# Layer a of a four-block transformer kernel: another division of the PSUM banks, maxima in pairs, norm chains spread

### What is the reference?

```python
x = x + attn_a(layernorm(x), w_qkv, w_out)   # 16 heads of width 8, causal, logits / sqrt(8)
x = x + ffn(layernorm(x))                    # shared expert and one of two routed, hidden 512, relu
x = x + attn_b(layernorm(x), Wk, bk, ...)    # 16 heads, queries are the normed x, values of width 512, gelu, Wf
x = x + ffn(layernorm(x))                    # the same weights as before
```

### What was edited?

In layer a the scores have four banks, one for each head of a unit, and each unit takes two exponentials of two heads each. The banks 4, 5 and 6 are shared by the maxima, the turns of the maxima, the turned outputs of a job and the slots; a program plans ahead, in TensorE's order, which bank each of them takes, and each waits for whatever had its bank before. In layer b scores keep three banks, bank 6 is again that of the denominators, and banks 3, 4 and 5 are shared. Maxima are dealt out to the steps in pairs of heads instead of whole units, so that the lead over the scores grows and shrinks more evenly. The slots of a chunk are spread over the steps up to a given end, the projections for layer b come after the next chunk's norm, and the statistics of a norm and the two masks of a gate are each split over two steps of VectorE. In layer b units with `kt % 3 != 2` are added up on GpSimd, instead of the first and the odd ones.

The diff, cut to its core:

```diff
-AHEAD = [(0, 8), (4, 8), (12, 12), (36, 12), (44, 16), (84, 16), (92, 20), (140, 20), (164, 8), (172, 12),
-         (196, 12), (204, 16), (244, 16), (252, 20), (NU, 20)]
-
-
-def ahead(t):
+AHEAD = [(0, 8), (12, 12), (44, 16), (92, 20), (140, 20), (156, 8), (172, 12), (204, 16), (252, 20), (NU, 20)]
+
+
+def pairs_ahead(t):
     if t < 0:
-        return RAMP
...
+    return 2 * AHEAD[-1][1]
+
+
+def pairs_done(t):
+    return max(0, min(2 * NU, 2 * (t + 1) + pairs_ahead(t)))
 
...
+
+NEW_PAIRS = {t: list(range(pairs_done(t - 1), pairs_done(t))) for t in STEPS}
+MAX_STEP = [next(t for t in STEPS if pairs_done(t) >= 2 * FIRST[j + 1]) for j in range(len(JOBS))]
+
+
+def pair(p):
+
+    return p // 2, ((1, 0), (3, 2))[p % 2]
+
+
 assert all(MAX_STEP[j] + TURN_LAG < FIRST[j] for j in range(len(JOBS)))
 
 
-SUMMED = [n for n, (j, kt) in enumerate(UNITS) if JOBS[j][0] == 1 and (kt == 0 or kt % 2 == 1)
+SUMMED = [n for n, (j, kt) in enumerate(UNITS) if JOBS[j][0] == 1 and (kt % 3 != 2)
...
-BACK, RING, DEN, PV = 3, 4, 6, 7
+
+DEN, PV = 6, 7
+
+
+def score_bank(n, h):
+    return h if n < HALF else (n + h) % 3
+
+
+def shared_banks(t):
+    return (4, 5, 6) if t < HALF - RAMP else (4, 5) if t < HALF + LAG else (3, 4, 5)
 
 
 def groups(n):
 
-    if n % 3 == 1:
+    if n < HALF:
         return [(0, 2), (2, 4)]
-    return [(0, 2), (2, 3), (3, 4)] if n % 3 == 0 else [(0, 1), (1, 2), (2, 4)]
+    return [[(0, 2), (2, 3), (3, 4)], [(0, 2), (2, 4)], [(0, 1), (1, 2), (2, 4)]][n % 3]
 
 
...
-    entries = {}
+
+    entries, at = {}, {}
     for t in STEPS:
-        step = [("max", m, h) for m in NEW_MAXIMA[t] for h in (1, 0, 3, 2)]
+        step = [("max", pair(p)[0], h) for p in NEW_PAIRS[t][:2] for h in pair(p)[1]]
+        step += [("out", j, 0) for j in range(HALF_JOBS) if FIRST[j + 1] - 1 + LAG + OUT_LAG[0] == t]
+        step += [("max", pair(p)[0], h) for p in NEW_PAIRS[t][2:] for h in pair(p)[1]]
         step += [("turn", j, 0) for j in range(len(JOBS)) if MAX_STEP[j] + TURN_LAG == t]
         for x in step:
+            at.setdefault(t, []).append(len(entries))
             entries[x] = len(entries)
...
+ENTRY, RING_STEP = ring_entries()
+RING_OUT = {e: j for (what, j, _), e in ENTRY.items() if what == "out"}
...
+
+NORM_STEPS = TPC // 2 + 3
+
+CHAIN_ENDS = [52, 100, 150, 205, 246, 280, 318]
...
+
+    def spread(chain, first, end):
+
+        wide = max(1.0, (end - first) / sum(x[3] for x in chain))
+        free, at = first, float(first)
+        for what, i, part, steps in chain:
+            free = put(max(free, int(at)), what, i, part) + steps
+            at += steps * wide
+        return free
...
-    t = -RAMP + 4
+    put(-RAMP + TPC // 2, "norm", 3)
+    t = -RAMP + NORM_STEPS
...
+        chain = [("back", c, 0, 1), ("project", c, 0, 2)] + norm("f", c)
+        if c == 0:
+            chain[-1] = chain[-1][:3] + (NORM_STEPS,)
+        else:
+            chain += project_for_b(c - 1)
+        t = spread(chain + up_and_down(c) + norm("b", c), t, CHAIN_ENDS[c])
+    t = spread(project_out(0) + norm("f", CHUNKS) + project_for_b(CHUNKS - 1) + up_and_down(CHUNKS), t, CHAIN_ENDS[CHUNKS])
+    for c in range(1, CHUNKS - 1):
+        t = max(t, FIRST[QUADS * (CHUNKS + c + 1)] + LAG + OUT_LAG[1] + 1)
+        t = spread(project_out(c), t, 0)
+        t = spread(norm("f", CHUNKS + c), t, 0) - 1 + NORM_STEPS
+        t = spread(up_and_down(CHUNKS + c), t, CHAIN_ENDS[CHUNKS + c])
...
+def plan_banks():
+
+    ring, slots, had, turn, use = {}, {}, {}, 0, 0
+    last_use = {}
+
+    def take(t, held, ring):
+
+        def late(x):
+            return ring and x in had and had[x][0] == "slot" and BEHIND[had[x][1]][0] >= t - 1 - (BEHIND[had[x][1]][1] in ("q", "k", "turn", "gate"))
+        return min((x for x in shared_banks(t) if x != held and not late(x)), key=lambda x: last_use.get(x, -1))
+
+    held = None
+    for t in (HEAD, *STEPS, TAIL):
+        for e in RING_STEP.get(t, ()):
+            b = take(t, held, True)
+            use += 1
+            ring[e] = b, had.get(b)
+            had[b], last_use[b] = ("ring", e), use
+        for e in AT[t]:
+            _, what, i, part = BEHIND[e]
+            if what in ("norm", "gelu"):
+                slots[e] = None, None
+                continue
+            if what in ("down", "project") and part > 0:
+                b = slots[e - 1][0] if BEHIND[e - 1][1] == what else slots[max(x for x in slots if BEHIND[x][1:3] == (what, i))][0]
+                slots[e] = b, None
+            elif t == HEAD:
+                b = 7 - turn % 8
+                turn += 1
+                slots[e] = b, had.get(b)
...
+            else:
+                b = take(t, held, False)
+                slots[e] = b, had.get(b)
+            use += 1
+            had[b], last_use[b] = ("slot", e), use
+            held = b if what == "down" and part < 2 * TPC - 1 or what == "project" and i >= CHUNKS and part < TPC - 1 else None
+        if t == HEAD:
+            had, last_use, turn = {}, {}, 0
+    return ring, slots
+
+
+RING_BANK, SLOT_BANK = plan_banks()
+
+DEN_BEFORE = ("ring", max(e for e in RING_BANK if RING_BANK[e][0] == DEN)), ("slot", max(
+    e for e in SLOT_BANK if SLOT_BANK[e][0] == DEN and HEAD < BEHIND[e][0] < TAIL))
...
-                for e in AT.get(t - 2, ()):
+                for e in AT.get(t - 1 - TPC // 2, ()):
...
+        def pe_shared(pe, had):
+
+            if had is None:
+                return
+            kind, e = had
+            if kind == "slot":
+                name, count = freed(e)
+                pe.wait_ge(a[name] if name in a else s[name], count)
+            elif e in RING_OUT:
+                pe.wait_ge(a["o"], RING_OUT[e] + 1)
+            else:
+                pe.wait_ge(a["ring_free"], FREED[e])
...
-                pe.wait_ge(a["ring_free"], e - 1)
+            pe_shared(pe, RING_BANK[e][1])
...
+        def pe_maxima(pe, p):
+            m, heads = pair(p)
+            for h in heads:
+                pe_maximum(pe, m, h)
...
-            if starts and JOBS[j - 1][:2] == (1, 0):
+            if n == HALF:
+                for had in DEN_BEFORE:
+                    pe_shared(pe, had)
+            elif starts and JOBS[j - 1][:2] == (1, 0):
...
-                new = NEW_MAXIMA[t]
+                new = NEW_PAIRS[t]
                 if n is not None:
                     pe_score(pe, n, 0)
-                if new:
-                    pe_maximum(pe, new[0], 1)
-                    pe_maximum(pe, new[0], 0)
+                for p in new[:1]:
+                    pe_maxima(pe, p)
                 if n is not None:
                     pe_score(pe, n, 1)
                 if 0 <= t - LAG < NU:
                     pe_values(pe, t - LAG)
                 if n is not None:
                     pe_score(pe, n, 2)
-                if new:
-                    pe_maximum(pe, new[0], 3)
-                    pe_maximum(pe, new[0], 2)
+                for p in new[1:2]:
+                    pe_maxima(pe, p)
                 if n is not None:
                     pe_score(pe, n, 3)
-                for m in new[1:]:
-                    pe_maximum(pe, m, 1)
-                    pe_maximum(pe, m, 0)
                 for j, (layer, c, _) in enumerate(JOBS):
                     if layer == 1 and c >= 1 and FIRST[j + 1] - 1 + LAG + DEN_LAG == t:
                         pe_denominators(pe, j, bank[DEN])
                     if (layer == 0 or c >= 1) and FIRST[j + 1] - 1 + LAG + OUT_LAG[layer] == t:
-                        pe_out(pe, j, bank[DEN])
+                        pe_out(pe, j, bank[DEN] if layer else bank[RING_BANK[ENTRY["out", j, 0]][0]])
                 if t - LAG in DIRECT:
                     pe_direct(pe, t - LAG)
-                for m in new[1:]:
-                    pe_maximum(pe, m, 3)
-                    pe_maximum(pe, m, 2)
+                for p in new[2:]:
+                    pe_maxima(pe, p)
                 for j in range(len(JOBS)):
                     if MAX_STEP[j] + TURN_LAG == t:
                         pe_turn_max(pe, j)
                 for e in AT[t]:
                     pe_behind(pe, e)
             pe.wait_ge(a["exp"], BASE[NU])
-            pe.wait_ge(a["ring_free"], len(ENTRY))
+            pe.wait_ge(a["ring_free"], FREED[-1])
...
@@ -1105,9 +1188,9 @@
                 dve.wait_ge(s["added"], k + 1)
             if i >= 2:
                 dve.wait_ge(*y_ready(i - 2))
-            for t in range(TPC):
+            for t in tiles:
                 nc.vector.bn_stats(stats[:, i % 2, t, :], x_c[c][:, t, :]).then_inc(s["stats"], 1)
-            for t in range(TPC):
+            for t in tiles:
                 dve.wait_ge(s["stats"], TPC * i + t + 1)
                 nc.vector.bn_aggr(mean_var[:, i % 2, t, :], stats[:, i % 2, t, :]).then_inc(s["aggr"], 1)
 
...
+        def dve_masked(expert, source):
+
+            nc.vector.scalar_tensor_tensor(masked[:, expert, :], source, 0.0, yT[:, :], (ALU.is_le, ALU.is_gt)[expert],
```

(123 more changed lines are left out.)

31 lines of the change are left out of this document (11 added, 20 removed).

### What does the profiler show before the change?

How to read it: one execution, slowest core, us unless ns; L and a number is a source line. 1 busy time by engine, 2 the same in 40 slices (tenths; PEclk the granted TensorE clock), 3 DMA queues, 4 the chain that set the end, 5 groups by cost and what they waited for, 6 DMA issues and landing times.

```text
span 1346.6 us, 22224 instructions
## 1 busy us (share of the span) xinstructions
PE 1203.2 (89%) x7704; PEld 409.2 (30%) x7704; DVE 845.9 (63%) x2940; ACT 712.7 (53%) x1055; POOL 365.2 (27%) x402
## 2 busy tenths in 40 slices
PE   4888898898998899997899998899989999899977
PEld 2222223322242222421232342232333224222435
DVE  3666776688777777742677667577657766583002
ACT  7334553476544756576435534655554554655641
POOL 4321210212103110120222223344413443454520
PEclk8666798899996979998879997999998999899988
DMA  5713000310003000010303000400000000000000
GB/s 155 172 49 68 2 2 1 48 48 1 2 1 71 25 1 2 1 48 1 48 2 48 2 1 1 95 2 2 1 10 1 2 1 1 9 2 2 9 0 9
DMA packets 36032, 31.78 MB, mean 24 GB/s; under 512 B 4048, under 2 KB 35408, under 8 KB 35920
## 3 DMA queue, kind: packets, MB, share of 16 engines
q1 hardware_dynamic: 35920, 30.36, 9.9%
HBM read 16.33 MB, written 13.63 MB: 22 GB/s over the span
## 4 chain that ended last, share of the span: by engine, by line
PE 69%; issue 13%; DVE 8%; ACT 8%; DMA 1%; SPq 0%; POOL 0%; DVEq 0%; ACTq 0%
PE psum L721 16%; PE psum L703 13%; PE psum L689 9%; PE psum L826 8%; PE psum L834 7%; PE psum L737 6%; ACT probs L929 5%; DVE above_out L1050 4%; DVE max_parts L1050 2%; PE psum L856 2%; PE psum L769 1%; PE psum L809 1%; PE psum L756 1%; PE psum L799 1%; DVE hidden L1155 1%
## 5 line engine op out<-in xcount | busy, mean ns | idle before, releaser
L1050 DVE CUSTOM_DVE_ANT_0 above_out<-psum,above 128x512 bf16<-128x512 f32 (+3 forms) x1280 | 725.3, 607 | 374.4 <-PE psum L689 369.2
L929 ACT ACTIVATE probs<-psum 128x512 f32<-128x512 f32 (+5 forms) x853 | 593.2, 716 | 574.0 <-PE psum L703 566.2
L689 PE MATMUL psum<-k_rows,q_rows 48*128 48x512 bf16 (+3 forms) x1280 | 420.6, 385 | 67.8 <-DVE max_parts L1050 57.3
L703 PE MATMUL psum<-q_rows,k_rows 51*128 51x512 bf16 (+3 forms) x1280 | 397.9, 380 | 27.7 <-ACT probs L929 25.4
L703 PEld LDWEIGHTS psum<-q_rows,k_rows 51*128 51x128 bf16 x1280 | 99.8, 95 | 436.6 <-ACT probs L929 231.4
L538 POOL TENSOR_SCALAR_AFFINE_SELECT probs<-probs 128x512 f32<-128x512 f32 x128 | 81.5, 636 | 410.9 <-ACT probs L929 410.9
L721 PE MATMUL psum<-probs,va_mem 128*32 128x512 f32 (+3 forms) x1280 | 172.3, 615 | 0.0
L689 PEld LDWEIGHTS psum<-k_rows,q_rows 48*128 48x128 bf16 x1280 | 98.2, 95 | 200.9 <-DVE max_parts L1050 179.3
L721 PE MATMUL psum<-probs,v_b 128*32 128x512 f32 (+3 forms) x1280 | 158.3, 568 | 0.2 <-ACT sums L936 0.2
L552 POOL TENSOR_TENSOR k_rows<-k_rows,probs 128x2048 f32<-128x2048 f32 x24 | 109.0, 4543 | 94.8 <-ACT probs L929 94.8
L1050 DVE DVE_READ_ACCUMULATOR2_ANT max_parts<- 128x1 f32 x1280 | 106.3, 83 | 0.0
(11 more groups left out here) (88 smaller groups left out, 624.8 us busy)
## 6 DMA issues: line engine op xcount, KB each, us to landing
q_rows<-rows_b_q SPq DMA_DIRECT2D x8, 384.0 KB, 5.8
k_rows<-rows_b_k SPq DMA_DIRECT2D x8, 384.0 KB, 9.1
q_rows<-rows_a_q SPq DMA_DIRECT2D x6, 384.0 KB, 6.4
k_rows<-rows_a_k SPq DMA_DIRECT2D x6, 384.0 KB, 9.5
rows_a_q<-hidden SPq DMA_DIRECT2D x4, 384.0 KB, 2.6
rows_a_k<-hidden SPq DMA_DIRECT2D x4, 384.0 KB, 3.4
w_sb<-in_w SPq DMA_DIRECT2D x2, 768.0 KB, 8.6
rows_b_q<-hidden SPq DMA_DIRECT2D x4, 384.0 KB, 2.6
```

The costliest lines, as they stand in the source:

```text
L689: nc.tensor.matmul(bank[RING + e % 2][:, 0:w], q_rows[rows, (CHUNKS * layer + c) % 2, u, i * P:(i + 1) * P], k_rows[rows, key_slot(layer, ...
L703: done = nc.tensor.matmul(bank[score_bank(n, h)][:, 0:w], k_rows[rows, key_slot(layer, kt // TPC), u, kt % TPC * P:(kt % TPC + 1) * P], q_ ...
L929: nc.scalar.activation(probs[:, n % SLOTS, first:end, 0:w], psum[:, b:b + end - first, 0:w], ACT.Exp, scale=HD ** -0.5 if JOBS[j][0] == 0 ...
L1050: nc.vector.tensor_tensor_reduce(above_out[:, e % 2, 0:w], bank[RING + e % 2][:, 0:w], mask, 1.0, -3e38, ALU.add, ALU.max, max_parts[:, j ...
```

### How long did it take before?

| | before |
|---|---|
| median of 3 runs | 1341.15 us (1339.07 to 1349.94) |
| the profiled execution | 1348.34 us, its span 1346.6 us |
| TensorE matmuls busy | 1203.2 us, 89% of the span |
| VectorE busy | 845.9 us, 63% |
| ScalarE busy | 712.7 us, 53% |
| GpSimd busy | 365.2 us, 27% |
| mean granted TensorE clock | 0.901 |
| chain of work that ended last | TensorE 69%, issue 13%, VectorE 8%, ScalarE 8% |

### What happened to the run time?

The kernel now needs 3.3% less time.

The changed kernel takes 1299.29 us (median of 4 runs, 1290.07 to 1307.49) against 1344.69 us for the kernel before beside it: a ratio of 0.9673, with an interval from 0.9621 to 0.9726. The profiled execution took 1295.84 us, its span is 1294.1 us, and its mean granted TensorE clock 0.920; before it was 1346.6 us at 0.901.

The account below looks back on a forecast made before the run. TensorE was taken to bound the kernel where the change acts. Terms of 8, 13, 4 and 6.5 us gave about 31 us at best, taken as 27 after returned waits: 1314 us, range 1290 to 1339.

Parts of the forecast that it names:

- The fourth score bank: Layer a: scores wait for the exponential four back, not three; 8 of 11.8 us of waits saved.
- Sharing and pairs together: Layer a: three shared banks help maxima in slot-free steps, even pairs remove eight-maxima steps; a third of 30.6 and 9.7, 13 us.
- The 52 us of named waits: Layer a, TensorE: 30.6 us for maxima, 11.8 for exponentials, 9.7 for turns of maxima; everything else is TensorE working.
- Layer b, 4 us forecast: Layer b: waits were 19.3 and 11.0 us, with three score banks as before; 4 us saved.
- Summed units: Layer b: 12 units move from TensorE to GpSimd, 48 matmuls of 0.135 us fewer, 6.5 us; GpSimd's additions cost nothing.
- Time given back: Some of the 31 us returns as waits on slots whose bank a maximum held, leaving 27; 4 us.
- the way to a slower kernel: Layer a: late evictions stop maxima too, 0.15 us in each of 160 steps; about 1358 us; slower by over 1%: 0.10.

### Why was the prediction right, and where it was too small?

The forecast was 1314 us, 27 us of gain; it came to 1299 us, 45 us. The direction and the cause, PSUM banks that let TensorE go on, were right. The main cause is the division of the banks in layer a: with the old division put back and all the rest kept, the kernel took 1329.9 us, a ratio to the kernel before of 0.987 instead of 0.967, so that some 26 of the 44 us that these ratios stand for go with it; the intervals of the two reach 9 and 7 us to either side. At an equal mean clock of 0.925 the two kernels are 30 us apart (1320.3 and 1290.1 us). The even deal of maxima in pairs has some 14 us (1311.0 us with whole units), of which about 7 are left at an equal clock. Two other parts show nothing in the medians: with the slots not spread out the kernel took 1294.7 us, with the old rule for summed units 1298.4 us. The split of the norm's statistics and of the gate's masks was not tested alone, and no kernel had both the banks and the pairs undone. The time fell inside the range although three terms of the sum were off: two were too small, and one did not show.

- **The fourth score bank, 8 us forecast.** With three score banks and the sharing kept the kernel took 1307.1 us, 10 us more by the ratios, and TensorE's waits for exponentials in layer a were 13.0 us instead of 1.9 (11.2 before). The size was about right, if anything small: at an equal mean clock of 0.925 the two kernels are 16 us apart (1306.2 and 1290.1 us). It needs the sharing to show in the medians: with four score banks and nothing shared the kernel took 1323.3 us, which the intervals do not tell from the whole old division (0.9875 and 0.9868). There the turned outputs go into the ring of two banks, and TensorE waits 9.0 us in layer a to write them, against none with a bank of their own. That this is the whole reason is not shown.
- **Sharing and pairs together, 13 us forecast for layer a.** This was the term that was mis-sized. From the old division to shared banks, with three score banks in both, the ratio goes from 0.9868 to 0.9746, some 16 us; the pairs have 14 us more, 30 in all, though much of the pairs' part lies in layer b. The step that failed was that sharing "helps the maxima only in steps without a slot", with a third of the named waits as its price. What shortened is the step behind a slot-free one, with a slot or without. TensorE passes a slot-free step with four maxima in about 2.0 us, while VectorE's instruction for one maximum takes 0.6 us on average, some 2.4 us for four (an estimate from these two); TensorE runs ahead and stops in the next step, and a bank more carries it over. Of 112 steps of layer a that ran at the full clock both with the old division and in the changed kernel, the 40 that follow a slot-free step hold 22.2 us of gain, 12.5 of it in steps that have a slot, and all others together lose 1.9.
- **The 52 us of named waits as the bound of what layer a has to give.** This premise failed too. Idle time did not fall (143.4 us before, 146.9 after) while the span fell by 52.5 us. Some of that fall in busy time is the clock, 0.87 before and 0.91 after in layer a, but not all: in the 112 steps at the full clock the same matmuls took 20.3 us less, and only 9.2 us of it had been idle time. The ends of matmuls are modelled in this profile and reach past the point where the next could have started, so that a short stall is booked partly as busy: in one step a stop of 0.77 us showed as 0.54 us idle. The Trainium skill, "Trainium Kernel Development and Optimization", section Performance Expectations, calls matmul busy time a bad metric for how close a kernel is to roofline (the bound that the peak rates set), because matmuls are pipelined; this trace agrees that busy time misleads, with the other 11.0 us, which stood as busy time.
- **Layer b, 4 us forecast.** It shortened by 12.7 us although slots moved into it. With whole units instead of pairs it took 654.0 us against 643.1, at a clock of 0.93 against 0.95, so the pairs, and the clock with them, are most of this; the prediction had counted them as an aid to the ring of layer a alone.
- **Summed units, 6.5 us forecast.** The arithmetic was off by two: the row counts records, and a float32 matmul leaves two here, so for 48 matmuls 96 records went (896 to 800) and busy time fell by 11.2 us. None of it shows in the medians (1298.4 us with the old rule); two pairs of runs at nearly equal mean clocks have the old rule 5 and 8 us slower, so it stays open. That GpSimd's extra additions cost nothing on the path fits the record: GpSimd was busy 54.5 us more, and TensorE's waits for exponentials over the span were 18.0 us with them and 17.3 with the old rule.
- **Time given back, 4 us forecast, and the way to a slower kernel.** New waits did come: in layer a those for outputs in the ring, for the copy of the sums and for placed maxima went from 1.5 to 15.1 us. They lie inside the measured effects, far from the 44 us that separate the forecast from a time of 1358 us.
- **The clock, not in the forecast.** The profiled pair has 0.901 and 0.920, but at 0.905 the kernels are 40 us apart, so it carries only a few of the 45 us.

### What carries over to other kernels?

Where engines with unlike speeds share steps of unlike length, a buffer more is worth most behind the short steps: look at the step after the one in which the fast engine ran ahead. To size the gain, take the time from start to start of the instructions around the wait, and not the idle time that the profile names, which was 9 of 20 us here. A further score bank that takes banks from their other users can cost about what it saves unless the users share what is left: here it showed nothing in the medians without sharing, and 10 us with it.

### What did the runs show of the hardware?

- Of the 112 steps at the full clock, 66 took the same time within 0.1 us in two kernels that ran on different occasions: a step repeats closely at one level of the clock, so that a difference well above 0.1 us points to the program.
- The granted clock of one kernel moves between its runs, and the time with it: the kernel before took 1337.1 us at 0.917 and 1350.0 us at 0.901 on one chip. A profile of each kernel is therefore no measure of a difference of 1%.
